# Short GpSimd steps for the normalizations and adjacent gram blocks in a graph kernel on eight cores

## The diff under test

Three things are changed. The negated means and all but one of the variance guards move from VectorE to GpSimd, which gets a small constant tile for them; the guard of the last tile stays on VectorE. TensorE runs `gram_fill(b, LANG)` directly ahead of `gram_fill(b, GRAV)` in both blocks. The lists of ScalarE, VectorE and GpSimd are put in another order; VectorE now takes the low part of M's first quarter in the middle of block 0's weights.

The diff, cut; the lists of calls are shown where the text speaks of them:

```diff
@@ setup @@
+        zero_eps = sb("zero_eps", [PART, 2])
+        guarded_last = sem("guarded_last")
-        POOL_CONSTANTS, MASK_DONE, W1_DONE = 2, 5, 6
+        POOL_CONSTANTS, MASK_DONE, W1_DONE = 4, 7, 8
@@ TensorE @@
             z_fill(0, GRAV, 2)
-            gram_fill(0, LANG)
             z_fill(0, GRAV, 3)
             z_fill(1, LANG, 0)
+            gram_fill(0, LANG)
             gram_fill(0, GRAV)
...
             z_fill(1, GRAV, 0)
-            gram_fill(1, LANG)
             z_fill(1, GRAV, 1)
             z_fill(1, GRAV, 2)
             z_fill(1, GRAV, 3)
             m_fill(0)
+            gram_fill(1, LANG)
             gram_fill(1, GRAV)
@@ ScalarE, the end of its list @@
             w1(4)
+            w1(5)
             seed_bias(6)
-            w1(5)
             seed_bias(7)
+            h1(6)
             w1(6)
-            h1(6)
+            w1(7)
             h1(7)
-            w1(7)
@@ VectorE: a wait in lang_positive and in grav_rows, and functions @@
+                if b > 0:
+                    dve.wait_ge(k_step, k_at(b - 1, "K_SUM"))
-            def negate_mean(n, t):
...
-            def guard_variance(n, t):
...
+            def guard_last():
+                t = TILES - 1
+                dve.wait_ge(moments[1], TILES)
+                dve.tensor_scalar(var_e[1][:, t:t + 1], mv[1][:, t, 1:2], LN_EPS, None, ALU.add).then_inc(guarded_last, 1)
@@ VectorE: block 0 and 1, the new order (cut) @@
             lang_turn_norms(0)
+            grav_distance(0)
+            take_m(0)
             grav_masked(0)
+            column_factors(0, LANG)
             lang_rows(0)
             lang_cols(0)
...
+            turn_weights(0)
+            grav_turn_squares(1)
+            take_m(1)
+            lang_rows(1)
+            take_m(2)
+            column_factors(1, GRAV)
             column_factors(1, LANG)
+            take_m(3)
+            grav_rows(1)
             lang_cols(1)
+            degrees(1, LANG)
+            kt_squares(0)
@@ VectorE: the end of its list (negate_mean and guard_variance taken out throughout) @@
             mix_sums(4)
-            guard_variance(0, 7)
             mean_variance(1, 4)
-            guard_variance(1, 4)
             mix_sums(5)
-            negate_mean(1, 4)
             mean_variance(1, 5)
-            guard_variance(1, 5)
             mix_sums(6)
-            negate_mean(1, 5)
             mean_variance(1, 6)
-            guard_variance(1, 6)
-            negate_mean(1, 6)
             mix_sums(7)
             mean_variance(1, 7)
-            guard_variance(1, 7)
+            guard_last()
             out_tile_norm(7)
@@ GpSimd @@
+            def negate_mean(n, t):
+                pool.wait_ge(moments[n], t + 1)
+                pool.tensor_tensor(neg_m[n][:, t:t + 1], zero_eps[:, 0:1], mv[n][:, t, 0:1], ALU.subtract)\
+                    .then_inc(negated[n], 1)
+            def guard_variance(n, t):
+                pool.wait_ge(moments[n], t + 1)
+                pool.tensor_tensor(var_e[n][:, t:t + 1], mv[n][:, t, 1:2], zero_eps[:, 1:2], ALU.add)\
+                    .then_inc(guarded[n], 1)
...
+            guard_variance(0, 6)
+            negate_mean(0, 6)
             inverse_deviation(0, 6)
+            guard_variance(0, 7)
             inverse_deviation(0, 7)
+            negate_mean(0, 7)
+            guard_variance(1, 4)
+            negate_mean(1, 4)
             inverse_deviation(1, 4)
+            guard_variance(1, 5)
             out_shift(4)
+            negate_mean(1, 5)
             inverse_deviation(1, 5)
+            guard_variance(1, 6)
             out_shift(5)
+            negate_mean(1, 6)
             inverse_deviation(1, 6)
             out_shift(6)
             inverse_deviation(1, 7)
```

More of the change, by code:

```diff
@@ L529, in _ @@
             take_z(0, LANG, 0)
+            split(hT_raw1, hT_hi[1], 2, hT1_loaded[2])
             take_z(0, LANG, 1)
@@ L532, in _ @@
             take_z(0, LANG, 3)
-            split(hT_raw1, hT_hi[1], 2, hT1_loaded[2])
             split(hT_raw1, hT_hi[1], 3, hT1_loaded[3])
@@ L537, in _ @@
             take_z(0, GRAV, 1)
+            split(o_raw, o_hi, 0, o_loaded[0])
+            split(v_raw, v_hi, 1, v_loaded[1])
             take_z(0, GRAV, 2)
             take_z(0, GRAV, 3)
-            split(o_raw, o_hi, 0, o_loaded[0])
             scale_squares(0, GRAV)
+            split(o_raw, o_hi, 1, o_loaded[1])
+            split(v_raw, v_hi, 2, v_loaded[2])
+            scale_squares(0, LANG)
             take_z(1, LANG, 0)
             take_z(1, LANG, 1)
+            take_z(1, LANG, 2)
+            split(o_raw, o_hi, 2, o_loaded[2])
+            take_z(1, LANG, 3)
             seed_bias(0)
[L545 to L549, removed]
+            take_z(1, GRAV, 0)
+            take_z(1, GRAV, 1)
             exponentials(0)
-            split(o_raw, o_hi, 2, o_loaded[2])
             split(v_raw, v_hi, 3, v_loaded[3])
             split(o_raw, o_hi, 3, o_loaded[3])
-            take_z(1, LANG, 3)
-            take_z(1, GRAV, 0)
-            take_z(1, GRAV, 1)
+            take_z(1, GRAV, 2)
+            take_z(1, GRAV, 3)
+            take_m(0)
+            take_m(1)
+            seed_bias(1)
+            seed_bias(2)
+            take_m(2)
             scale_squares(1, LANG)
-            take_z(1, GRAV, 2)
+            seed_x(0)
+            take_m(3)
+            scale_squares(1, GRAV)
             kt_squares(0)
-            take_z(1, GRAV, 3)
-            scale_squares(1, GRAV)
-            take_m(0)
+            take_y(0)
             exponentials(1)
[L564 to L570, removed]
             seed_x(1)
@@ L574, in _ @@
             h1(0)
+            seed_x(2)
             h1(1)
-            seed_x(2)
+            w1(0)
             take_y(3)
             seed_x(3)
-            w1(0)
-            take_y(4)
             w1(1)
             kt_squares(1)
+            seed_bias(3)
+            take_y(4)
             h1(2)
-            seed_bias(3)
             seed_x(4)
@@ L590, in _ @@
             w1(3)
-            take_y(6)
             seed_bias(4)
             seed_bias(5)
+            take_y(6)
             h1(4)
@@ L782, in mean_variance @@
                 dve.bn_aggr(mv[n][:, t, :], st[n][:, t, :]).then_inc(moments[n], 1)
-            def negate_mean(n, t):
-                dve.wait_ge(moments[n], t + 1)
-                dve.tensor_scalar(neg_m[n][:, t:t + 1], mv[n][:, t, 0:1], -1.0, None, ALU.mult)\
-                    .then_inc(negated[n], 1)
-            def guard_variance(n, t):
-                dve.wait_ge(moments[n], t + 1)
-                dve.tensor_scalar(var_e[n][:, t:t + 1], mv[n][:, t, 1:2], LN_EPS, None, ALU.add)\
-                    .then_inc(guarded[n], 1)
+            def guard_last():
+                t = TILES - 1
+                dve.wait_ge(moments[1], TILES)
+                dve.tensor_scalar(var_e[1][:, t:t + 1], mv[1][:, t, 1:2], LN_EPS, None, ALU.add).then_inc(guarded_last, 1)
             def out_tile_norm(t):
@@ L817, in _ @@
             diagonal(0, LANG)
+            squares(0, LANG)
             squares(0, GRAV)
-            squares(0, LANG)
             grav_turn_squares(0)
             grav_rows(0)
+            column_factors(0, GRAV)
             lang_squares_max(0)
-            column_factors(0, GRAV)
-            grav_distance(0)
             lang_positive(0)
             lang_turn_norms(0)
+            grav_distance(0)
+            take_m(0)
             grav_masked(0)
+            column_factors(0, LANG)
             lang_rows(0)
-            column_factors(0, LANG)
@@ L830, in _ @@
             lang_cols(0)
+            degrees(0, LANG)
+            degrees_max(0, LANG)
             degrees(0, GRAV)
-            degrees(0, LANG)
+            degrees_inverse(0, LANG)
             degrees_max(0, GRAV)
             degrees_inverse(0, GRAV)
-            degrees_max(0, LANG)
+            row_factors(0, LANG)
             row_factors(0, GRAV)
-            degrees_inverse(0, LANG)
-            row_factors(0, LANG)
+            scale_kernel(0, GRAV)
             scale_kernel(0, LANG)
-            scale_kernel(0, GRAV)
@@ L841, in _ @@
-            sum_kernels(0)
             diagonal(1, LANG)
-            turn_weights(0)
             squares(1, LANG)
             lang_squares_max(1)
+            sum_kernels(0)
+            diagonal(1, GRAV)
             lang_positive(1)
+            squares(1, GRAV)
             lang_turn_norms(1)
+            turn_weights(0)
+            grav_turn_squares(1)
+            take_m(1)
+            lang_rows(1)
+            take_m(2)
+            column_factors(1, GRAV)
             column_factors(1, LANG)
-            lang_rows(1)
@@ L850, in _ @@
-            diagonal(1, GRAV)
-            squares(1, GRAV)
-            grav_turn_squares(1)
+            take_m(3)
+            grav_rows(1)
             lang_cols(1)
-            column_factors(1, GRAV)
-            take_m(0)
-            grav_rows(1)
+            degrees(1, LANG)
```

(87 more changed lines are left out.)

## The computation

```python
z_l, z_g, v = h @ W_lang.T, h @ W_grav.T, h @ W_V.T          # per graph, 64 x 512
zn  = z_l / max(norm(z_l), EPS)
A_l = max(zn @ zn.T, 0) * not_eye                            # "lang" gram
d2  = max(sq + sq.T - 2 * z_g @ z_g.T, 0)                    # "grav" gram, sq = row sums of z_g**2
A_g = exp(-d2 / (2 sigma**2)) * not_eye
K_l = A_l * adj / max(rowsum(A_l * adj), EPS)                # the same for K_g
K   = w * K_l + (1 - w) * K_g
x1  = layernorm(x + (K @ v) @ W_O.T)                         # normalization 0
out = layernorm(x1 + adj * adj mixed over x1 + bias)         # normalization 1
# layernorm(x) = (x - mean) / sqrt(var + 1e-5)
```

## Baseline

| | |
|---|---|
| time, median of 3 runs | 124.06 us (124.0 to 124.2) |
| time of the profiled execution | 123.99 us |
| its span, slowest core (core 4) | 121.8 us |
| spans of cores 2 to 5, mean granted clock | 120.8 to 121.8 us, 0.819 to 0.828 |
| spans of cores 0, 1, 6, 7, mean granted clock | 107.6 to 108.8 us, 0.985 to 0.996 |
| TensorE busy | 114.8 us (94%) |
| VectorE / ScalarE / GpSimd busy | 55.0 / 55.2 / 28.7 us |
| TensorE in the chain that ended last | 91% |

### Profiler output for the unedited kernel

One profiled execution on the slowest core, in us unless ns is written; L12 is line 12 of the kernel. 1 busy time (PEld: TensorE's weight loads), 2 busy tenths in 40 slices (PEclk: granted clock), 3 DMA queues, 4 the chain that ended last, 5 costly groups with the idle time before them and its releaser, 6 DMA issues.

```text
span 121.8 us, 1782 instructions; the slowest of 8 cores (107.6 to 121.8 us)
## 1 busy us (share of the span) xinstructions
PE 114.8 (94%) x678; PEld 88.5 (73%) x678; DVE 55.0 (45%) x162; ACT 55.2 (45%) x112; POOL 28.7 (24%) x43
## 2 busy tenths in 40 slices
PE   6999999999999999999999999999999999999630
PEld 6988888888879888798887988888758468373100
DVE  0277850000002911996900275580063098298972
ACT  4223754731030679511550065136129458568670
POOL 1000084520000598603700000000003024023560
PEclk9998888888888888888888888888888888888885
DMA  4899999999500000000000000000000002204035
GB/s 106 186 282 334 313 313 295 290 324 207 220 0 5 0 0 0 0 8 3 0 0 0 5 0 0 0 0 0 0 0 0 0 5 86 86 0 168 4 129 215
DMA packets 5959, 10.92 MB, mean 90 GB/s; under 512 B 576, under 2 KB 704, under 8 KB 5952
## 3 DMA queue, kind: packets, MB, share of 16 engines
q1 hardware_dynamic: 5808, 10.55, 28.8%
q10 hardware_dynamic: 144, 0.26, 0.6%
HBM read 8.72 MB, written 2.10 MB: 89 GB/s over the span
## 4 chain that ended last, share of the span: by engine, by line
PE 91%; DVE 5%; POOL 1%; issue 1%; POOLq 1%
PE gram L292 8%; PE ring L314 7%; PE ring L274 7%; PE ring L315 7%; PE ring L275 7%; PE ring L276 7%; PE ring L316 7%; PE ring L383 4%; PE ring L323 4%; PE ring L256 4%; PE ring L257 3%; PE ring L258 3%; PE gram L274 3%; PE gram L276 3%; PE gram L275 3%; PE ring L375 3%
## 5 line engine op out<-in xcount | busy, mean ns | idle before, releaser
L967 POOL TENSOR_TENSOR rstd<-var_e,minus_half 128x1 f32<-128x1 f32 x16 | 8.5, 545 | 48.8 <-DVE var_e L791 48.7
L658 DVE TENSOR_TENSOR D<-gram,small_in 128x256 f32<-128x256 f32 x4 | 1.6, 420 | 29.9 <-PE gram L292 29.9
L314 PE MATMUL ring<-lang_hi,hT_hi 128*128 128x512 f32 x32 | 14.2, 444 | 0.0
L315 PE MATMUL ring<-lang_lo,hT_hi 128*128 128x512 f32 x32 | 13.9, 433 | 0.0
L316 PE MATMUL ring<-lang_hi,hT_lo 128*128 128x512 f32 x32 | 13.9, 433 | 0.0
L774 DVE BATCH_NORM_STATS2 st<-ring 128x6 f32<-128x512 f32 x8 | 5.3, 689 | 15.6 <-PE ring L323 15.6
L434 ACT ACTIVATE zT<-ring 128x512 f32<-128x512 f32 x12 | 6.8, 597 | 11.6 <-PE ring L276 9.5
L454 ACT ACTIVATE scale_cols<-scale_turned 32x128 f32<-32x128 f32 x16 | 4.9, 307 | 12.6 <-DVE scale_turned L667 12.2
L314 PEld LDWEIGHTS ring<-lang_hi,hT_hi 128*128 128x128 f32 x32 | 7.0, 218 | 4.2 <-issue 2.0
L292 PEld LDWEIGHTS gram<-zT 128*64 128x64 f32 x256 | 8.9, 155 | 1.6 <-issue 1.6
L292 PE MATMUL gram<-zT 128*64 128x64 f32 x256 | 9.5, 242 | 0.0
(11 more groups left out here) (103 smaller groups left out, 246.6 us busy)
## 6 DMA issues: line engine op xcount, KB each, us to landing
stage<-xT SPq DMA_DIRECT2D x8, 256.0 KB, 8.1
stage<-x SPq DMA_DIRECT2D x2, 1024.0 KB, 9.4
out<-stage SPq DMA_DIRECT2D x7, 256.0 KB, 2.0
stage<-w_langT SPq DMA_DIRECT2D x4, 256.0 KB, 6.6
stage<-w_gravT SPq DMA_DIRECT2D x4, 256.0 KB, 8.1
stage<-w_v SPq DMA_DIRECT2D x4, 256.0 KB, 7.1
stage<-w_oT SPq DMA_DIRECT2D x4, 256.0 KB, 7.3
bias_b<-bias SPq DMA_DIRECT2D x1, 256.0 KB, 12.2
```

Source lines behind the costliest of these rows:

```text
L314: pe.matmul(fill_bank(n), hT_hi[b][:, c, sl], M_hi[:, c, :], start=c == 0, stop=False)
L315: pe.matmul(fill_bank(n), hT_hi[b][:, c, sl], M_lo[:, c, :], start=False, stop=False)
L967: pool.tensor_tensor(rstd[n][:, sl], var_e[n][:, sl], minus_half[:, 0:1], ALU.pow)\
```

## Timing with the edit

The edit saved 1.0% of the run time.

The changed kernel takes 122.84 us (median of six runs, 122.65 to 123.0); the kernel before took 124.16 us beside it (124.0 to 124.61). The ratio is 0.990, with a 95% interval from 0.988 to 0.992: it is about 1.2 us faster.

A forecast was written before the change was run, and what follows sets the result against it. The prediction took TensorE to bound the kernel until about 111 us, and turns of TensorE, ScalarE, VectorE and GpSimd to bound the tail. It summed 124.06 - 0.44 - 0.1 = 123.5 us, with a range of 122.9 to 124.5 us.

The forecast's parts named there:

- two are left of four returns to large matmuls, that takes off 2 x 0.22 = 0.44 us: TensorE's chain: the first large matmul behind a gram takes 0.48 us instead of 0.26; adjacent grams save 0.44 us.
- it stays within 0.3 us: The tail, bound by turns of TensorE, ScalarE, VectorE and GpSimd: its length stays within 0.3 us of what it was.
- 0.1 us taken off in the sum: In the sum for the whole kernel: 0.1 us subtracted besides the 0.44 us, with no working given.
- hang on the scaled weights of tile 7: Tail: the last mix, ahead of the last statistics, waits for these at 115.02 us, no earlier relative to the attention.
- No stall for M, with 1 us to spare: VectorE reaches M's last quarter at about 79 us; tile 0's y needs it near 80.7: no stall, about 1 us spare.

## Looking back

### Why the prediction was right in direction and too small

**The main cause of the 1.2 us is the placing of the two grams of a block next to each other: 0.39 us for each of the two pairs, 0.78 us in all.** The kernel is bound by TensorE until 111 us, and a switch from large matmuls to the 64 small ones of a gram and back costs 0.39 us at a granted clock of 0.81. With one pair alone made adjacent in the kernel before, the mean core span fell by 0.40 us at the full clock (48 spans against 104). With the grams put apart again in the changed kernel, the distance between the two blocks' grams went from 29.86 back to 30.24 us for the one switch that lies in it, and the time from 122.84 to 123.47 us (0.8 us when each is taken against the runs of the kernel before beside it).

**The step that failed: "two are left of four returns to large matmuls, that takes off 2 x 0.22 = 0.44 us".** The mechanism held, and the term was mis-sized: it measured 0.78 us. The prediction counted only the way out of a gram, the large matmul of 0.48 us in place of 0.26. It took the 2.30 us of a gram as its own length, but 0.17 us of that belongs to the switch: two grams in a row take 4.43 us, not 4.60. The trace of the kernel before had a sign of it: TensorE's weight loads were idle for 0.4 us ahead of each of the four grams, 1.6 us in all, and after the change 0.8 us. That 0.4 us and the 0.39 us saved are close; that the one is the cause of the other was not tested. The Trainium skill, "TensorE: Matmul & The Clock Gate", under "What happens when you issue a matmul", says that the drain of a matmul is hidden by the next one, and that a single one that can't hide it pays for it. The trace fits that as far as it goes: inside a run of large matmuls they follow each other without a gap every 0.26 us, and 0.39 us is lost at the two edges together; no run here shows which part of the edge is drain.

**The tail: "it stays within 0.3 us", with 0.1 us taken off in the sum.** The 0.1 us came without a working, so that it is close is luck in part. Right in size: 0.15 to 0.16 us at the lower clock, from 8.30 to 8.14 us, and GpSimd's last power started 7.57 us after the attention of tile 6 instead of 7.72. The reason given was half right. The last statistics do wait for the last mix; but the prediction had that mix hang on the scaled weights of tile 7, which it said would come no earlier after the attention. They came 0.76 us earlier (4.00 us after it instead of 4.76), and the mix then hung on the centred tile 7, which ended 4.92 us after it; before, the scaled weights ended 5.11 us after it. The gain belongs to steps and orders together: with the steps moved alone and the old orders the scaled weights came 0.29 us earlier at the full clock and the tail went from 8.28 to 7.97 us, with steps and new orders to 7.75. With the new orders alone it rose to 9.49 us: the scaled weights of tile 7 came 0.71 us later than in the kernel before, held up by guards that stood late in VectorE's list, and the centred tile 7 behind them.

**"No stall for M, with 1 us to spare": right on the slowest core**, where the stretch from the last gram to the first attention is 19.05 us before and after. At the full clock the new orders do stall TensorE when the grams stand apart (17.92 us instead of 16.47), and do not with the grams adjacent (16.48).

**What the prediction did not have at all is 0.35 us outside the span.** The time of a run less its longest span was 2.09 to 2.24 us in every run of the kernel before that has spans and of the kernel with one pair adjacent, and 1.73 to 1.85 us in every run of the five kernels that have the constant tile, its two fills and the new semaphore; the orders without these had 2.15 us in the one run taken. So it goes with the tile, the fills or the semaphore. Which of them, and how, stays open. Nothing shows that the time only moved into the front of the span: at the full clock block 0's GRAV gram starts 32.55 us into it in the mean with the tile and the semaphore (14 cores of two kernels with the grams apart) and 32.79 us in the kernel before (4 cores).

The sum: 0.78 + 0.15 + 0.35 = 1.28 us; the medians differ by 1.32 us, and the ratio says 1.0 to 1.5 us.

### What to carry to other kernels

Where TensorE is the bound, count its switches between long and short matmuls, and look at both edges of one: the idle time of the weight loads ahead of the short ones (0.4 us here), not only the first long one behind them (0.22 us longer). One pair put together in the old kernel then gives the price, 0.39 us here. Orders of several engines are laid out for each other: here new orders without the steps they were made for cost 0.6 us of a core's span at the lower clock and 2.9 us at the full one, so one part put back alone prices the misfit too, and a part done alone in the old kernel is the cleaner test. Keep time and span apart when a few tenths matter, and compare distances inside a trace rather than ends.

### What the runs showed that was not expected

Adding a tile of 128x2 with two fills of 0.10 us and one semaphore, whatever else was changed, went with 0.35 us less between the longest span and the time of the run (1.79 us against 2.14 us in the mean, eleven and thirteen runs on one chip). The Trainium skill, "Runtime: NRT & Kernel Launch", under "The ~15µs preamble/postamble breakdown", lists barriers and resets of semaphores around a kernel; no trace here shows them, and it names nothing that would get shorter with a semaphore more.

The granted clock fell on some cores and not on others in one and the same execution: with the kernel before, four cores had 0.82 and spans of 120.8 to 121.8 us and four had 0.99 and 107.6 to 108.8 us. In the changed kernel's profiled execution all eight had 0.82 or 0.83.
